# Graph network on one core: edges laid on 127 partitions instead of 128

## The diff under test

`P`, on which the edges lie, becomes 127; `PN = 128` is used for the nodes. T becomes 3255, so each layer has 651 batches. The sync engine's loads of source numbers and stores of scan state go as two transfers each, of partitions 0 to 111 and 112 to 126, and the semaphore counts that wait for them double. The gathers are still five a batch, now of 127 rows. Elsewhere tiles are renamed from `P` to `PN` or cut to `P` rows.

```diff
-P = 128
+P = 127
+PN = 128
+MAIN = 112
...
-NT = -(-N // P)
+NT = 99
+NTN = -(-N // PN)
 NPAD = NT * P
+NROWS = NTN * PN
...
             def load_src(k, b, r):
-                sp.dma_start(src_ring[:, r, :], src[:, bass.ds(b * SB, SB)]).then_inc(src_loaded[k][r], 16)
+                for lanes in (slice(0, MAIN), slice(MAIN, P)):
+                    sp.dma_start(src_ring[lanes, r, :], src[lanes, bass.ds(b * SB, SB)]
+                                 ).then_inc(src_loaded[k][r], 16)
...
-                        sp.dma_start(running_v[:, bass.ds((i * RING + r) * BD, BD)], flat(state_ring[:, r])
-                                     ).then_inc(dumped[k][r], 16)
+                        for lanes in (slice(0, MAIN), slice(MAIN, P)):
+                            sp.dma_start(running_v[lanes, bass.ds((i * RING + r) * BD, BD)],
+                                         flat(state_ring[lanes, r])).then_inc(dumped[k][r], 16)
...
-                        pool.wait_ge(src_loaded[k][r], (i + 1) * 16)
+                        pool.wait_ge(src_loaded[k][r], (i + 1) * 32)
...
-                            dve.wait_ge(dumped[k][r], i * 16)
+                            dve.wait_ge(dumped[k][r], i * 32)
```

More of the change, by code:

```diff
@@ L47 @@
 ZERO_ROW = P * T
-NT = -(-N // P)
+NT = 99
+NTN = -(-N // PN)
 NPAD = NT * P
+NROWS = NTN * PN
 NB = 7
 NRING = 2
-NITERS = NT // (NB * NRING)
+NITERS = NTN // (NB * NRING)
 NBATCHES = NITERS * NRING
 HALF = 4
-HI = -(-N // P)
+HI = -(-N // PN)
 HI_SHIFT, LO_MASK = 7, 127
@@ L65 @@
 FAR = float(1 << 20)
-assert NT % (NB * NRING) == 0 and NITERS > 3 and ITERS > 3
+assert NTN % (NB * NRING) == 0 and NITERS > 3 and ITERS > 3
 def gnn_program(nc, x, src, dst, ea32, ea17, w1_msg, w1_root, w1_edge, w2_msg, w2_root, w2_edge,
@@ L80, in dram @@
             return nc.dram_tensor(name, shape, dt).ap()
-        table = [dram(f"table{k}", [NPAD, D]) for k in range(3)]
+        table = [dram(f"table{k}", [NROWS, D]) for k in range(3)]
         running = dram("running", [P * T + 1, D])
-        feat_dram = [dram(f"feat_dram{k}", [D, NPAD]) for k in range(3)]
-        node_row_dram = dram("node_row_dram", [HI, P], I32)
+        feat_dram = [dram(f"feat_dram{k}", [D, NROWS]) for k in range(3)]
+        node_row_dram = dram("node_row_dram", [HI, PN], I32)
         running_v = running[0:P * T, :].rearrange("(p t) f -> p (t f)", p=P)
-        table_v = [t.rearrange("(p t) f -> p (t f)", p=P) for t in table]
-        node_row_v = node_row_dram.rearrange("h l -> (h l)").rearrange("(p t) -> p t", p=P)
+        table_v = [t.rearrange("(p t) f -> p (t f)", p=PN) for t in table]
+        x_v = x.rearrange("p f -> (p f)")[0:NROWS * D].rearrange("(p f) -> p f", p=PN)
+        out_v = out.rearrange("p f -> (p f)")[0:NROWS * D].rearrange("(p f) -> p f", p=PN)
+        node_row_v = node_row_dram.rearrange("h l -> (h l)").rearrange("(p t) -> p t", p=PN)
         wt = {}
@@ L100, in gnn_program @@
         b3_sb = sb("b3_sb", [D, 1])
-        resid = sb("resid", [P, NT * D])
+        resid = sb("resid", [PN, NTN * D])
         keep_mul = sb("keep_mul", [P, T])
@@ L116, in gnn_program @@
         digit_ring = sb("digit_ring", [P, RING, 2, SB], BF16)
-        lo_hot = sb("lo_hot", [P, RING, SB, P], BF16)
+        lo_hot = sb("lo_hot", [P, RING, SB, PN], BF16)
         hi_hot = sb("hi_hot", [P, RING, SB, HI], BF16)
         hid_ring = sb("hid_ring", [D + 1, RING, SB * P])
[L122 to L133, removed]
+        row_ring = sb("row_ring", [PN, NRING, NB], I32)
+        agg = sb("agg", [PN, NRING, NB, D])
+        act_t = sb("act_t", [PN, NRING, NB, D])
+        feat = sb("feat", [PN, NRING, NB, D])
+        feat_t = sb("feat_t", [D, NRING, NB * PN])
+        prev_t = sb("prev_t", [D + 2, NRING, NB * PN])
+        store = sb("store", [PN, NRING, NB, D])
+        stats = sb("stats", [PN, NB, 6])
+        mean_var = sb("mean_var", [PN, NB, 2])
+        std = sb("std", [PN, NB])
+        rstd = sb("rstd", [PN, NB])
+        eps = sb("eps", [PN, 1])
         far_below = sb("far_below", [P, 1])
-        ident = sb("ident", [P, P])
-        iota_i = sb("iota_i", [P, P], I32)
-        iota_b = sb("iota_b", [P, P], BF16)
+        ident = sb("ident", [PN, PN])
+        iota_i = sb("iota_i", [PN, PN], I32)
+        iota_b = sb("iota_b", [PN, PN], BF16)
         first_i = sb("first_i", [P, 1], I32)
-        upper = sb("upper", [P, P])
+        upper = sb("upper", [PN, PN])
         cont_mul = sb("cont_mul", [P, 1])
@@ L151, in gnn_program @@
         ends = sb("ends", [D, P + 1])
-        count = sb("count", [HI, P])
+        count = sb("count", [HI, PN])
         total = sb("total", [HI, 1])
         before = sb("before", [HI, 1])
[L155 to L163, removed]
+        prefix = sb("prefix", [HI, PN])
+        empty = sb("empty", [HI, PN])
+        node_row_f = sb("node_row_f", [HI, PN])
+        node_row_i = sb("node_row_i", [HI, PN], I32)
+        zeros = sb("zeros", [PN, PN])
+        zeros_b = sb("zeros_b", [PN, PN], BF16)
+        bank = [ctx.enter_context(nc.psum_tensor(f"bank{k}", [PN, 512], F32)) for k in range(8)]
         term = bank[0:RING]
@@ L294, in node_batch_t @@
         def node_batch_t(i, q):
-            return bass.ds((i * NRING + q) * (NB * P), NB * P)
+            return bass.ds((i * NRING + q) * (NB * PN), NB * PN)
         def node_cols(i, q):
@@ L330, in stores @@
                     sp.wait_ge(feat_ready[2] if k == 2 else store_ready[k], i * NRING + q + 1)
-                    dest = out[:, node_cols(i, q)] if k == 3 else table_v[k][:, node_cols(i, q)]
+                    dest = out_v[:, node_cols(i, q)] if k == 3 else table_v[k][:, node_cols(i, q)]
                     source = feat if k == 2 else store
@@ L337, in node_phase @@
                     cut = NRING * NB * D
-                    sp.dma_start(resid[:, 0:cut], x[:, 0:cut]).then_inc(s_x_first, 16)
-                    sp.dma_start(resid[:, cut:NT * D], x[:, cut:NT * D]).then_inc(s_x_rest, 16)
+                    sp.dma_start(resid[:, 0:cut], x_v[:, 0:cut]).then_inc(s_x_first, 16)
+                    sp.dma_start(resid[:, cut:NTN * D], x_v[:, cut:NTN * D]).then_inc(s_x_rest, 16)
                     sp.dma_start(dst_sb[:, :], bass.AP(tensor=dst.tensor, offset=0, ap=[[T, P], [1, T + 1]])
@@ L415, in _ @@
         def _(pool):
-            pool.iota(iota_i[:, :], [[1, P]], base=0, channel_multiplier=0).then_inc(s_consts, 1)
+            pool.iota(iota_i[:, :], [[1, PN]], base=0, channel_multiplier=0).then_inc(s_consts, 1)
             pool.iota(first_i[:, :], [[0, 1]], base=0, channel_multiplier=T).then_inc(s_consts, 1)
@@ L421, in _ @@
             pool.affine_select(out=ident[:, :], in_=ident[:, :], compare_op=ALU.not_equal, fill=1.0,
-                               base=0, pattern=[[-1, P]], channel_multiplier=1).then_inc(s_ident, 1)
+                               base=0, pattern=[[-1, PN]], channel_multiplier=1).then_inc(s_ident, 1)
             pool.affine_select(out=upper[:, :], in_=upper[:, :], compare_op=ALU.is_gt, fill=0.0,
-                               base=0, pattern=[[1, P]], channel_multiplier=-1).then_inc(s_ident, 1)
+                               base=0, pattern=[[1, PN]], channel_multiplier=-1).then_inc(s_ident, 1)
             pool.wait_ge(s_dst, 16)
@@ L462, in stitch @@
                 for r in range(RING):
-                    pool.wait_ge(dumped[k][r], 16 * ITERS)
+                    pool.wait_ge(dumped[k][r], 32 * ITERS)
                 if k == 0:
@@ L517, in transpose_batch @@
                 for c in range(NB):
-                    last = nc.tensor.transpose(tr_ps[c // HALF][0:D, (c % HALF) * P:(c % HALF) * P + P],
+                    last = nc.tensor.transpose(tr_ps[c // HALF][0:D, (c % HALF) * PN:(c % HALF) * PN + PN],
                                                source[:, q, c, :], ident[:, :])
@@ L530, in root_batch @@
                 for c in range(NB):
-                    last = nc.tensor.matmul(tile_cols(root_ps[q], c), prev_t[0:rows, q, c * P:c * P + P],
+                    last = nc.tensor.matmul(tile_cols(root_ps[q], c), prev_t[0:rows, q, c * PN:c * PN + PN],
                                             w[:, :], start=True, stop=True)
@@ L542, in message_batch @@
                 for c in range(NB):
-                    last = nc.tensor.matmul(tile_cols(msg_ps, c), feat_t[:, q, c * P:c * P + P], MSG_W[k][:, :],
+                    last = nc.tensor.matmul(tile_cols(msg_ps, c), feat_t[:, q, c * PN:c * PN + PN], MSG_W[k][:, :],
                                             start=True, stop=True)
@@ L585, in edge_phase @@
                 if k == 0:
-                    nc.tensor.matmul(count_ps[0:HI, 0:P], zeros_b[:, 0:HI], zeros_b[:, :], start=True, stop=False)
+                    nc.tensor.matmul(count_ps[0:HI, 0:PN], zeros_b[0:P, 0:HI], zeros_b[0:P, :], start=True, stop=False)
                 def layer01(i, first):
@@ L597, in layer01 @@
                         for c in range(SB):
```

(34 more changed lines are left out.)

## The program it belongs to

```python
h = relu(layernorm(x))
# two max convolutions (edge_attr_32), leaky_relu after each
msg = h[src] @ W_msg + edge_attr_32 @ W_edge
agg = segment_max(msg, dst)                     # 0 where a node has no edge
h   = leaky_relu(agg + h @ W_root + b)          # twice, with weights 1 and 2
x   = x + h
h   = relu(layernorm(x))
# one sum convolution (edge_attr_17)
w   = relu(edge_attr_17 @ W1.T + b1) @ W2.T + b2
agg = segment_sum(w * h[src], dst)
x   = x + relu(h @ Ws.T + bs + agg @ Wn.T + bn)
```

## Baseline

| | before |
|---|---|
| median of the measured runs | 12864.31 us |
| span of the profiled execution | 12854.3 us |
| GpSimd (POOL) busy | 9654.6 us, 75% |
| TensorE matmul (PE) busy | 7050.3 us, 55% |
| VectorE (DVE) busy | 5492.7 us, 43% |
| ScalarE (ACT) busy | 1285.2 us, 10% |
| chain that ended last, largest shares | POOL 44%, issue 33%, DMA 12%, DVE 11% |
| granted TensorE clock | 0.5 in every slice |

### Profiler output for the unedited kernel

The page is one execution under the profiler, slowest core; times in us unless marked ns, Lnnn a source line. Parts: engine busy times, 40 slices in busy tenths (PEclk is TensorE's granted clock), DMA queues, the critical chain, the costliest instruction groups (busy, mean ns, idle before and its releaser), DMA issues.

```text
span 12854.3 us, 138414 instructions
## 1 busy us (share of the span) xinstructions
PE 7050.3 (55%) x26735; PEld 5559.8 (43%) x26735; DVE 5492.7 (43%) x13723; ACT 1285.2 (10%) x4110; POOL 9654.6 (75%) x9989
## 2 busy tenths in 40 slices
PE   5444444444444533333333333347777777777777
PEld 4444444444444533333333333335555555555555
DVE  6555555555555333333333333343333333333332
ACT  1000000000000000000000000011111111111111
POOL 5777777777777677777777777767777777777777
PEclk5555555555555555555555555555555555555555
DMA  3333333333333333333333333343333333333333
GB/s 112 88 88 88 89 88 88 88 89 88 88 88 89 105 92 92 92 92 92 92 92 92 92 92 92 92 106 87 87 86 86 87 86 87 86 86 86 87 86 93
DMA packets 980878, 1162.54 MB, mean 90 GB/s; under 512 B 504975, under 2 KB 752753, under 8 KB 980603
## 3 DMA queue, kind: packets, MB, share of 16 engines
q0 software_dynamic: 319200, 490.93, 19.9%
q1 hardware_dynamic: 661546, 671.36, 15.5%
q10 hardware_dynamic: 112, 0.04, 0.0%
HBM read 651.86 MB, written 509.46 MB: 90 GB/s over the span
## 4 chain that ended last, share of the span: by engine, by line
POOL 44%; issue 33%; DMA 12%; DVE 11%; POOLq 1%; PE 0%; DVEq 0%; ACT 0%; ACTq 0%; SPq 0%
POOL rows_ring L453 42%; DMA rows_ring<-table,src_ring 11%; DVE state_ring L979 7%; DVE rows_ring L964 3%; POOL agg L488 2%; POOLq L263 1%; DVE act_t L858 0%; PE bank L543 0%; DVEq L963 0%; PE bank L518 0%; DMA agg<-running,row_ring 0%; DMA resid<-in_x 0%; POOLq L451 0%; DMA fix_vals<-running,fix_row 0%; DMA running<-fix_vals,fix_row 0%
## 5 line engine op out<-in xcount | busy, mean ns | idle before, releaser
L453 POOL DMA_INDIRECT rows_ring<-table,src_ring x9675 | 9337.0, 965 | 3046.2 <-issue 2792.6
L598 PE MATMUL bank<-w_edge_sb,attr_ring 32*128 32x96 f32 x12900 | 3150.6, 427 | 2460.6 <-DMA attr_ring<-in_ea 2459.5
L964 DVE TENSOR_TENSOR rows_ring<-bank,rows_ring 128x480 f32<-128x480 f32 x1935 | 1272.4, 658 | 6556.3 <-DMA rows_ring<-table,src_ring 6533.8
L598 PEld LDWEIGHTS bank<-w_edge_sb,attr_ring 32*128 32x128 f32 x12900 | 2842.9, 324 | 2703.4 <-issue 2612.7
L979 DVE SCALAR_TENSOR_TENSOR state_ring<-state_ring,keep_ring,rows_ring 128x96 f32<-128x96 f32 x9675 | 3113.6, 322 | 445.3 <-DVE rows_ring L964 126.5
L616 PE MATMUL bank<-attr_ring,w_h_sb 18*96 18x512 f32 x1290 | 1297.7, 1107 | 929.6 <-DMA attr_ring<-in_ea 927.4
L606 PE MATMUL bank<-lo_hot,hi_hot 128*98 128x128 bf16 x3225 | 496.6, 319 | 2181.7 <-DVE hi_hot L958 2181.7
L629 PE MATMUL bank<-w_e_sb,hid_ring 97*128 97x96 f32 x6450 | 1579.4, 432 | 0.0
L629 PEld LDWEIGHTS bank<-w_e_sb,hid_ring 97*128 97x128 f32 x6450 | 1423.8, 329 | 178.7 <-issue 178.7
L606 PEld LDWEIGHTS bank<-lo_hot,hi_hot 128*98 128x98 bf16 x3225 | 360.5, 194 | 2337.3 <-DVE hi_hot L958 2337.1
L761 ACT ACTIVATE keep_ring<-keep_mul,far_below 128x5 f32 (+1 forms) x1290 | 385.7, 299 | 7788.5 <-DVE state_ring L979 7788.0
(11 more groups left out here) (101 smaller groups left out, 1077.5 us busy)
## 6 DMA issues: line engine op xcount, KB each, us to landing
running<-state_ring SPq DMA_DIRECT2D x1935, 240.0 KB, 2.0
rows_ring<-table,src_ring POOLq DMA_INDIRECT x9675, 2.6
attr_ring<-in_ea SPq DMA_DIRECT2D x1290, 80.0 KB, 2.2
src_ring<-in_src SPq DMA_DIRECT2D x1935, 2.5 KB, 1.7
attr_ring<-in_ea SPq DMA_DIRECT2D x645, 45.0 KB
feat_dram<-feat_t SPq DMA_DIRECT2D x42, 336.0 KB, 3.7
prev_t<-feat_dram SPq DMA_DIRECT2D x42, 336.0 KB, 3.5
table<-store SPq DMA_DIRECT2D x28, 336.0 KB, 2.4
```

The costliest lines, as they stand in the source:

```text
L453: pool.indirect_dma_start(rows_ring[:, r, c, :], None, table[k][:, :], bass.IndirectOffsetOnAxis(ap=src_ring[:, r, c:c + 1], axis=0),).the ...
L598: last = nc.tensor.matmul(term[r][:, c * D:c * D + D], attr_ring[0:DE0, r, c * P:c * P + P], w[:, :], start=True, stop=True)
L964: v.tensor_tensor(flat(rows_ring[:, r]), term[r][:, 0:BD], flat(rows_ring[:, r]), join).then_inc(combined[k], 1)
```

## On the chip

Run time went up by 121.8%.

With the change the kernel takes 28542.76 us (28538.4 to 28543.9, 4 runs) against 12868.87 us (12861.16 to 12875.03, 4 runs) before it: a ratio of 2.218, 95% interval 2.215 to 2.221. It is slower by 15,674 us.

A forecast was written before the change was run, and what follows sets the result against it. The prediction took GpSimd's gathers to bound the edge loops and summed 12864 + 113 (more batches) + 30 (slow load) - 980 (cheaper gathers) = 12,030 us, with a range of 10,500 to 13,040 us.

The forecast's parts named there:

- What limits the kernel: Edge loops: GpSimd's gathers set the pace, 6.3 us per batch of five; every other engine has slack.
- The price of a 127-row gather: Edge loops: a gather's cost to GpSimd falls from 965 to 865 ns, saving 980 us over 1953 batches.
- The rival that was given: Edge loops: preparing 127 rows costs GpSimd what 128 did, so about 13,000 us; chance of slower 0.45.
- The 18 more batches and the slow load: Edge loops and start: 18 more batches add 113 us, the unsplit load of dst some 30 us.
- The hold-up of the first node stage: Start: dst loaded by one DMA engine takes over 50 us and delays the first node stage some 30 us.
- The longer journey: Edge loops: a gather's landing grows from 2.6 to some 6 us, hidden by a ring of three batches.
- a guess of a tenth: Edge loops: a tenth taken off GpSimd's 965 ns per gather, giving 865 ns, with no row pricing it.

## Looking back

### Why the prediction was wrong

**The main cause.** A gather of 127 rows keeps GpSimd 2551 ns, one of 128 rows 965 ns, and GpSimd's gathers set the pace of the edge loops, which are nearly the whole kernel. 127 has no divisor up to 16 but 1, and the sizes of the packets show all its rows in one ring's list (a ring takes the entries for one of the 16 DMA engines). They show what else happens then: each of the other 15 rings gets a list just as long, of 4-byte entries that carry no row. GpSimd prepares 16 x 127 = 2032 entries in place of 16 x 8 = 128. The kernel before with its gathers alone cut to 127 rows took 28221.34 us against 12926.4 us; the changed kernel with its gathers alone put back to 128 took 13142.89 us.

Two kernels with five sizes of gather in each batch of the kernel before priced the sizes:

| rows of a gather | rings with rows x rows on each | GpSimd, median ns |
|---|---|---|
| 64 | 16 x 4 | 916 |
| 112 | 16 x 7 | 955 |
| 120 | 15 x 8 | 976 |
| 126 | 14 x 9 | 971 |
| 125 | 5 x 25 | 1198 |
| 124 | 4 x 31 | 1300 |
| 122 | 2 x 61 | 1668 |
| 113 | 1 x 113 | 2362 |
| 127 | 1 x 127 | 2544 |

The price follows the longest list, at (2544 - 976) / (127 - 8) = 13.2 ns for an entry of it, and neither the number of rows nor that of packets (64 for both 124 and 125 rows). That the time goes into preparing the entries is inferred from this fit and from the packets; no record shows GpSimd's work inside the instruction. Whether the time goes into the 15 lists without rows or into the one long list can't be told from these sizes, because the others are always as long as the longest.

**What limits the kernel: right.** The prediction said that GpSimd's gathers set the pace at 6.3 us a batch. After the change their busy time grew by 15,570 of the 15,682 us of the span, with the idle time before them unchanged.

**The price of a 127-row gather: wrong, and the step that failed.** The prediction took the rows to go to one engine, which they did, and concluded that GpSimd would prepare "one long list in place of sixteen short ones", 100 ns cheaper. It prepares sixteen long ones, 1586 ns dearer. That term was a saving of 980 us over 1953 batches and measured a loss: 9765 x 1.586 = 15,487 us. With 113 us for the 18 more batches and 52 us for the later start this makes 15,652 of the 15,674 us. The premise that was never examined is that a ring without rows costs nothing. The rival that was given, the same price as before and about 13,000 us, failed in the same way: neither counted the 1905 entries that carry no row.

**The 18 more batches and the slow load: right in kind.** They were put at 113 + 30 us. With gathers of 128 rows and all else of the change, the kernel took 1.017 times the kernel before (1.015 to 1.018), 216 us more. The prediction's estimate for the load of `dst` on one DMA engine, "over 50 us", comes to 85 us by its own figures (1613 KB at 4032 / 13.3 / 16 KB per us); the load, issued at 1.7 us, let GpSimd go at 77.1 us. The hold-up of the first node stage was forecast and is there, at 52 us where 30 us had been assumed: the sync engine was held for 72 us at the weight loads behind it (13 us before), and the table that the first gather reads was complete 52 us later. Of the 216 us, 51 are not covered by 113 + 52; traces of two chips put some 30 of them in the corrections and node stages, and the rest stays open.

**The longer journey: right, and of no consequence.** Landing was put at some 6 us and is 6.9 us (2.6 before), hidden by the ring of three batches: of GpSimd's 3068.9 us of idle time before the gathers, 58 us are the wait before the first one, and all but 0.3 us of the rest is "issue".

**The range.** It ended at 13,040 us because no row priced a 127-row gather, and the gap was filled with a guess of a tenth. A price that five instructions a batch pay on the busiest engine, and that no row shows, needs a wider range: here the time lies at more than twice its upper end.

### What to carry to other kernels

Give an indirect transfer a number of rows that divides over many rings: pad 127 to 128 with a harmless index rather than drop a row, since 128 rows cost 965 ns and 127 cost 2551; with the 128th index fixed at node 0 the changed kernel took 13142.89 us. Before the shape of a transfer on the busiest engine is changed, measure that instruction at the new shape, because its price can depend on the divisors of the count and not on its size. The packets of a queue, divided by its transfers, help to show how a shape was dealt out: 32 here where 14 to 16 rings carried rows, and 208 where one did.

### What the runs showed that was not expected

- Rings without rows aren't left empty. For a gather of n rows on k rings the other 16 - k get n/k entries of 4 bytes; the packet counts of the two kernels with five sizes in a batch (721,680 and 845,520) come out to the packet by this rule.
- GpSimd's price hardly depends on the rows: 64 rows cost 916 ns and 128 cost 944 (977 beside other sizes), so one gather of 128 is far cheaper than two of 64.
- In the kernels with five sizes in a batch some gathers took about 0.6 us longer than the median of their size (126 rows: 971 ns median, 1587 ns longest; 64 rows: 916 and 1581). The kernel before has such gathers too (944 ns median, 1508 ns longest). The cause stays open.
- The slow load of `dst` reached the first gather through the sync engine's queue. GpSimd had finished its masks at 93.5 us and sat idle for 58.27 us more, while the table stores came late behind weight loads whose issue had taken 72 us.
